# First mixture of experts: from every expert on every token to nine register-addressed spans of tokens sorted by expert

### What does this kernel compute?

```python
def _L0_ffn_ref(x, router_w, router_b, w1, b1, w2, b2):
    logits = jnp.einsum('bsd,de->bse', x, router_w) + router_b
    probs = jax.nn.softmax(logits, axis=-1)
    top1 = jnp.argmax(probs, axis=-1)
    out = jnp.zeros_like(x)
    for i in range(E):                      # E = 8
        h = jnp.einsum('bsd,df->bsf', x, w1[i]) + b1[i]     # 128 -> 1024
        a, g = jnp.split(h, 2, axis=-1)
        y = jnp.einsum('bsh,hd->bsd', a * jax.nn.sigmoid(g), w2[i]) + b2[i]   # 512 -> 128
        out = out + jnp.where((top1 == i)[..., None], y, 0.0)
    return out

x = x + _L0_xattn_ref(...)
x = x + _L0_ffn_ref(_layernorm(x, axis=-1), ...)
x = x + _L1_attn_ref(...)
```

### Which lines change?

- All 256 tokens of a core are treated as one list sorted by chosen expert. The router's choice of both streams is counted by small matmuls against a triangular matrix, which gives each token its slot; a one-hot 128x256 matrix per stream (`place`) gathers the tokens into sorted order by a matmul (`xT`).
- Each of the 12 weight blocks of an expert set (4 gate, 4 value, 4 output) is run over nine spans of 128 columns: expert 0 at column 0, experts 1 to 7 where their tokens begin, and one further span for the one expert whose tokens may be more than 128. A later span writes over what an earlier one wrote past its own tokens. The begins are made on VectorE, and TensorE loads them into registers; the moving operand and the PSUM destination of eight of the nine spans are at register addresses. The weights of the further span are copied by ScalarE from a register address (`spare_w`).
- The biases come from bf16 matmuls of three parts against the one-hot choice in sorted order, and the results are put back by transposes of `place` (`back`) and two matmuls per stream.
- Both streams meet in this stage: stream 0 runs the sorted part, stream 1 only its router and its way back. TensorE waits for all expert weights before the first span. The router's logits are computed from the raw tokens and corrected for mean and deviation afterwards. Two small loads (`pairs`, `slots`) and three rearranging ones are added, and the 64+128 columns of expert biases leave the `cols` load. `TURNS` and `HUMS` are recorded anew.

```diff
+            sp.dma_start(Sorted.raw[:, 0, :], io["pairs"]).then_inc(pairs_raw_in, 16)
+            sp.dma_start(Sorted.slots, io["slots"]).then_inc(slots_in, 16)
...
+            sp.wait_ge(pairs_split, 2 * PARTS - 1)
+            for k in range(PARTS):
+                sp.dma_start(Sorted.pairs_bf[k * E0:(k + 1) * E0, :].rearrange("e (q c) -> e q c", c=FLAT),
+                             Sorted.raw_bf[:, k, :]).then_inc(pairs_in, 16)
...
+        def expert_w(e, part, b):
+            a = e * X0 + {"gate": 256 * b, "value": 256 * b + 128, "out": 2 * F0 + 128 * b}[part]
+            return w("L0f_x", a, a + 128) if e < E0 else Sorted.spare_w[:, a - E0 * X0:a - E0 * X0 + 128]
+        def pair_bias(part, b):
+            a = {"gate": 256 * b, "value": 256 * b + 128, "out": 2 * F0}[part]
+            return Sorted.pairs_bf[:, a:a + 128]
+        def windows(begins):
+            return [(0, slice(0, S)), (E0, bass.ds(begins[0], S))] + [(e, bass.ds(begins[e], S)) for e in range(1, E0)]
+        def sorted_pe(pe, at, z):
+            if z.i:
+                enter(pe, z)
+                pe.wait_ge(*at("x_done", 0))
+                pe.wait_ge(rows_in, 16)
+                a, _ = RAT["L0f_rb"]
+                nc.tensor.matmul(z.bank[0][:, 0:E0], ones[:, :], w("L0f_rw"), start=True, stop=True)
+                nc.tensor.matmul(z.bank[0][:, E0:2 * E0], ones[0:1, 0:128], rows[0:1, a:a + E0], start=True,
+                                 stop=True).then_inc(slot_psum, 1)
+                yield
+            enter(pe, z)
+            pe.wait_ge(*at("x_done", 0))
+            nc.tensor.transpose(z.bank[2][:, 0:128], z.x, ident).then_inc(z.sem["xnT_psum"], 1)
+            yield
+            yield from hums(z, 1, 4)
+            pe.wait_ge(*at("xnT_ready", 1))
+            nc.tensor.matmul(z.bank[3][:, 0:E0], z.xnT, w("L0f_rw"), start=True, stop=True).then_inc(z.sem["r_psum"], 1)
+            yield
+            if z.i:
+                yield from return_pe(pe, z)
+                return
+            yield from hums(z, 1, 4)
+            pe.wait_ge(*at("r_step", 8))
+            nc.tensor.matmul(slots_psum, ones_bf[:, :], below[:, 0, :, :], start=True, stop=False)
+            pe.wait_ge(*streams[1].at("L0_ffn")("r_step", 7))
+            nc.tensor.matmul(slots_psum, ones_bf[:, :], below[:, 1, :, :], start=False, stop=False)
+            nc.tensor.matmul(slots_psum, before_bf, picks[:, :, 0:E0], start=False, stop=True).then_inc(slot_psum, 1)
+            yield
+            for other in streams:
+                ins = nc.tensor.matmul(z.bank[2][0:PARTS * E0, TOKENS + other.i * S:TOKENS + (other.i + 1) * S],
+                                       picks[:, other.i, :], ident_bf, start=True, stop=True)
+            ins.then_inc(sorted_psum, 1)
+            yield
+            yield from hums(z, 1, 4)
+            for other in streams:
+                pe.wait_ge(*other.at("L0_ffn")("xn_ready", 1))
+                pe.wait_ge(placed, PLACED["place%d" % other.i])
+                ins = nc.tensor.matmul(streams[1].bank[3][:, 0:TOKENS], other.xn, Sorted.place[:, other.i, :],
+                                       start=(other.i == 0), stop=(other.i == NB - 1))
+            ins.then_inc(sorted_psum, 1)
+            for g in range(NB):
+                for other in streams:
+                    ins = nc.tensor.transpose(back_psum[:, (g * NB + other.i) * S:(g * NB + other.i + 1) * S],
+                                              Sorted.place[:, other.i, g * S:(g + 1) * S], ident)
+            ins.then_inc(sorted_psum, 1)
+            yield
+            pe.wait_ge(drawn, DRAWN["picks_T"])
+            for other in streams:
+                pe.wait_ge(drawn, DRAWN["place_bf%d" % other.i])
+                ins = nc.tensor.matmul(z.bank[2][0:PARTS * E0, 0:TOKENS], picks[:, other.i, :], Sorted.place_bf[:, other.i, :],
+                                       start=(other.i == 0), stop=(other.i == NB - 1))
+            ins.then_inc(sorted_psum, 1)
+            yield
+            yield from hums(z, 1, 3)
+            pe.wait_ge(placed, PLACED["begins"])
+            _, from_ = nc.values_load_multi_w_load_instructions(
+                begins[0:1, 0:E0], engines=[mybir.EngineType.PE], min_val=0, max_val=TOKENS,
+                skip_runtime_bounds_check_because="they are counts of the 256 tokens, made on the chip from one-hot rows")
+            gates_ps, values_ps, out_ps = z.bank[0], z.bank[1], streams[1].bank[2]
+            first, *others = windows(from_)
+            def window_pe(dst, part, b, window):
+                e, at_ = window
+                ins = nc.tensor.matmul(dst[:, at_], expert_w(e, part, b), Sorted.xT[:, at_], start=True, stop=True)
+                if e == E0 - 1:
+                    ins.then_inc(z.sem["f_psum"], 1)
+            def bias_block_pe(b):
+                for part, at_ in (("gate", 0), ("value", TOKENS)):
+                    ins = nc.tensor.matmul(bias_psum[b][:, at_:at_ + TOKENS], pair_bias(part, b), Sorted.expert_of, start=True,
+                                           stop=True)
+                return ins
+            pe.wait_ge(drawn, DRAWN["xT"])
+            pe.wait_ge(zero_set, 1)
+            for come in experts_in:
+                pe.wait_ge(come, 16)
+            for b in range(NBLK):
+                if b:
+                    pe.wait_ge(biased, 2 * b - 1)
+                window_pe(gates_ps, "gate", b, first)
+                if b == 0:
+                    window_pe(values_ps, "value", b, first)
+                pe.wait_ge(drawn, DRAWN["w%d" % b])
+                for n, window in enumerate(others):
+                    if b == 0 and n == 4:
+                        yield
+                        pe.wait_ge(drawn, DRAWN["expert_of"])
+                        pe.wait_ge(pairs_in, 16 * PARTS)
+                        bias_block_pe(0).then_inc(sorted_psum, 1)
+                    window_pe(gates_ps, "gate", b, window)
+                yield
+                if b:
+                    pe.wait_ge(biased, 2 * b)
+                    window_pe(values_ps, "value", b, first)
+                for window in others:
+                    window_pe(values_ps, "value", b, window)
+                yield
+                if b == 0:
+                    pe.wait_ge(placed, PLACED["begin"])
+                    for k in range(1, NBLK):
+                        ins = bias_block_pe(k)
+                    ins.then_inc(sorted_psum, 1)
+                    yield
+            pe.wait_ge(*at("f_ready", NBLK - 1))
+            pe.wait_ge(drawn, DRAWN["back"])
+            for e, at_ in [first] + others:
+                if e == E0:
+                    pe.wait_ge(drawn, DRAWN["w_out"])
+                for b in range(NBLK):
+                    if (e, b) == (0, NBLK - 1):
+                        pe.wait_ge(*at("f_ready", NBLK))
+                    ins = nc.tensor.matmul(out_ps[:, at_], expert_w(e, "out", b), Sorted.hT[:, b, at_], start=(b == 0),
+                                           stop=(b == NBLK - 1))
+            ins.then_inc(z.sem["ye_psum"], 1)
+            yield
+            yield from hums(z, 1, 3)
+            pe.wait_ge(drawn, DRAWN["yT"])
+            for g in range(NB):
+                nc.tensor.transpose(y_psum[g], Sorted.yT[:, g, :], ident).then_inc(sorted_psum, 1)
+            yield
+            yield from return_pe(pe, z)
+        def return_pe(pe, z):
+            y = z.bank[3][:, 0:D]
+            pe.wait_ge(drawn, DRAWN["yT"])
+            nc.tensor.matmul(y, Sorted.picks_T[:, z.i, :], pair_bias("out", 0), start=True, stop=False)
+            yield
+            yield from hums(z, 2, 3)
+            pe.wait_ge(placed, PLACED["y0"])
+            nc.tensor.matmul(y, Sorted.back[:, 0, z.i, :], Sorted.y[:, 0, :], start=False, stop=False)
+            pe.wait_ge(drawn, DRAWN["y1"])
+            nc.tensor.matmul(y, Sorted.back[:, 1, z.i, :], Sorted.y[:, 1, :], start=False, stop=True).then_inc(z.sem["y_psum"], 1)
+            yield
...
+        def sorted_act(act, at, z):
+            if z.i:
+                act.wait_ge(slot_psum, 1)
+                nc.scalar.activation(router_c[:, 0, :], z.bank[0][:, 0:E0], ACT.Identity, scale=-1.0)
+                nc.scalar.copy(router_c[:, 1, :], z.bank[0][:, E0:2 * E0]).then_inc(router_set, 1)
+                yield
+            flip_act(act, at, z, z.xnT)
+            yield
+            if z.i:
+                return
+            def drawn_act(name, wait, dst, src):
+                act.wait_ge(sorted_psum, SORTED_PSUM[wait])
+                nc.scalar.copy(dst, src).then_inc(drawn, 1)
+            def spare_act(a, n):
+                at_, _ = WAT["L0f_x"]
+                nc.scalar.copy(Sorted.spare_w[:, a:a + n], w_all[:, bass.ds(from_ + (at_ + a), n)]).then_inc(drawn, 1)
+            drawn_act("picks_T", "picks_T", Sorted.picks_T.rearrange("p z s -> p (z s)"), z.bank[2][0:PARTS * E0, TOKENS:2 * TOKENS])
+            yield
+            for i in range(NB):
```

(249 more changed lines are left out.)

180 lines of the change are left out of this document (68 added, 112 removed), and 42 rows, old and new, of tables (COLS, TURNS).

### What does the profiler show before the change?

One profiled execution on the slowest core, in us unless ns is written; L12 is line 12 of the kernel. 1 busy time (PEld: TensorE's weight loads), 2 busy tenths in 40 slices (PEclk: granted clock), 3 DMA queues, 4 the chain that ended last, 5 costly groups with the idle time before them and its releaser, 6 DMA issues.

```text
span 243.2 us, 5749 instructions; the slowest of 8 cores (242.3 to 243.2 us)
## 1 busy us (share of the span) xinstructions
PE 229.8 (95%) x2169; PEld 175.6 (72%) x2169; DVE 162.4 (67%) x538; ACT 140.3 (58%) x402; POOL 39.6 (16%) x92
## 2 busy tenths in 40 slices
PE   7989899999999999799999999889999998989996
PEld 3456467899999985475787645546887874759995
DVE  5275996656876658977853456988599245667555
ACT  3555573678878925786845334856258565326331
POOL 3063500000000011003013231001434320110000
PEclk9999999999999999999999999899999999999999
DMA  6999999600000029200000000000000000000000
GB/s 135 331 304 334 324 312 332 224 0 0 3 1 4 0 65 375 81 3 3 3 4 0 3 0 0 0 3 0 4 0 3 0 3 0 1 0 4 0 3 22
DMA packets 3921, 17.52 MB, mean 72 GB/s; under 512 B 563, under 2 KB 1459, under 8 KB 3126
## 3 DMA queue, kind: packets, MB, share of 16 engines
q1 hardware_dynamic: 3894, 17.16, 21.9%
HBM read 17.02 MB, written 0.13 MB: 71 GB/s over the span
## 4 chain that ended last, share of the span: by engine, by line
PE 67%; DVE 18%; ACT 4%; issue 4%; DMA 3%; POOL 2%; SPq 1%; DVEq 0%; ACTq 0%; POOLq 0%
PE ps L960 9%; PE ps L934 9%; PE ps L961 9%; PE ps L548 5%; PE ps L540 4%; DVE smx L619 4%; DVE p L623 3%; PE ps L430 3%; DMA small<-in_small 3%; PE ps L442 2%; PE ps L1419 2%; PE ps L506 2%; POOL rstd L411 2%; PE ps L1407 2%; PE ps L1172 1%
## 5 line engine op out<-in xcount | busy, mean ns | idle before, releaser
L411 POOL TENSOR_TENSOR rstd<-mv,neghalf 128x1 f32<-128x1 f32 x34 | 18.7, 551 | 146.5 <-DVE mv L407 140.7
L960 PE MATMUL ps<-xnT,w_all 128*128 128x128 f32 x192 | 37.9, 279 | 0.0
L961 PE MATMUL ps<-xnT,w_all 128*128 128x128 f32 x192 | 37.1, 275 | 0.0
L934 PE MATMUL ps<-w_all,hT 128*128 128x128 f32 x192 | 30.2, 276 | 0.0
L960 PEld LDWEIGHTS ps<-xnT,w_all 128*128 128x128 f32 x192 | 29.2, 192 | 0.9 <-issue 0.4
L961 PEld LDWEIGHTS ps<-xnT,w_all 128*128 128x128 f32 x192 | 29.1, 192 | 0.0
L1000 ACT ACTIVATE sg<-ps,gate_half 128x128 f32<-128x128 f32 x64 | 24.1, 377 | 8.6 <-PE ps L961 8.1
L430 PE MATMUL ps<-zeros_bf 128*128 128x512 bf16 x93 | 28.5, 382 | 0.0
L934 PEld LDWEIGHTS ps<-w_all,hT 128*128 128x128 f32 x192 | 25.6, 192 | 0.4 <-DVE acc L1105 0.4
L1058 DVE SCALAR_TENSOR_TENSOR hT<-sg,val 128x128 f32<-128x128 f32 x64 | 16.8, 287 | 11.3 <-ACT val L1001 11.0
L1001 ACT ACTIVATE val<-ps,cols 128x128 f32<-128x128 f32 x64 | 24.2, 379 | 0.0
(11 more groups left out here) (307 smaller groups left out, 432.4 us busy)
## 6 DMA issues: line engine op xcount, KB each, us to landing
w_all<-in_w SPq DMA_DIRECT2D x4, 1536.0 KB, 17.9
w_all<-in_w SPq DMA_DIRECT2D x1, 3076.0 KB, 11.0
w_all<-in_w SPq DMA_DIRECT2D x1, 2048.0 KB, 30.3
w_all<-in_w SPq DMA_DIRECT2D x5, 256.0 KB, 22.8
w_all<-in_w SPq DMA_DIRECT2D x1, 768.0 KB, 27.8
w_all<-in_w SPq DMA_DIRECT2D x1, 512.0 KB, 6.4
wide_bias<-in_wide_bias SPq DMA_DIRECT2D x1, 384.0 KB, 7.0
wt<-in_qw SPq DMA_DIRECT2D x1, 384.0 KB, 23.1
```

Source lines behind the costliest of these rows:

```text
L411: nc.gpsimd.tensor_tensor(z.rstd, z.mv[:, 1:2], neghalf[:, :], ALU.pow).then_inc(z.sem["rstd"], 1)
L934: ins = nc.tensor.matmul(z.bank[3][:, 0:D], z.hT[:, e % 2, b, :], m.weights(i, "out"), start=(b == 0), stop=(b == m.nb - 1))
L960: nc.tensor.matmul(gate_ps, m.weights(j, "gate"), z.xnT, start=True, stop=True)
L961: nc.tensor.matmul(value_ps, m.weights(j, "value"), z.xnT, start=True, stop=True).then_inc(z.sem["f_psum"], 1)
```

### How long did it take before?

| what | value |
|---|---|
| time, median of 3 runs | 245.4 us |
| profiled execution, slowest core, span | 243.2 us (cores 242.3 to 243.2) |
| TensorE busy | 229.8 us, 95% |
| VectorE / ScalarE busy | 162.4 us, 67% / 140.3 us, 58% |
| granted TensorE clock, mean of each core | 0.993 to 1.000 |

### Faster or slower?

The kernel now needs 2.5% more time.

The kernel after takes 251.55 us (median of 4 runs, 249.71 to 253.31) against 245.24 us before. The ratio is 1.025, with a 95% interval of 1.017 to 1.032: slower, though whether by more than 2% stays unclear, where 238.4 us and faster were forecast. The ratios here leave out executions in which one die ran slower, so a ratio can differ from that of the medians. The profiled execution is the one of 249.71 us. In it the slowest core (core 5) spans 247.9 us and the other seven 243.0 to 244.3 us.

A forecast was written before the change was run, and what follows sets the result against it. TensorE was taken to bound the mixture: 18.8 us of its work go, about 2 us and waiting come back, so samples are ready 8.5 us earlier; less 1.5 us allowance, 7 us gained: 238.4 us, range 234 to 245.

The forecast's parts named there:

- everything behind the mixture is unchanged and follows directly: In the stages after the mixture: nothing changes, so the 7 us gained in the mixture carry through to 238.4 us.
- an allowance of 1.5 us: In the mixture: 1.5 us taken off the 8.5 us gain for a lower TensorE clock after the thin entry, or register arithmetic.
- 192 less 108 matmuls: In the mixture: matmuls of 0.224 us fall from 43 us to 24.2 us, so 18.8 us of TensorE work go.
- the matmuls and their handovers: In the mixture's spans: 24.2 us of matmuls, 1 us of bias work and 1 us of handovers, from 51.5 to near 77.7.
- 8.0 us between the start of the second sample's statistics and the first span: At the mixture's entry: from 43.51 us, router steps, slot sums, placing, gather and begins run until the spans start at 51.5.
- The way back: At the mixture's end: halving, transposing, copying, putting back and the residual, five dependent steps, 3 us, both samples ready at 80.7.
- one way to a slower kernel: In TensorE's queue: register addresses for 96 spans raise a span from 0.22 to 0.35 us; 12.5 us come back, about 249 us.

### Why was the prediction wrong?

The kernel was forecast at 238.4 us and takes 251.55 us. The main cause is not the sorted mixture but what was recorded anew with it: the interleaving of the two streams' steps, and the places of TensorE's filler matmuls, in the nine stages behind the mixture. With the order and fillers of the kernel before put back there, and the sorted mixture kept, the kernel takes 238.36 us. With the new order and fillers put behind the old mixture, the kernel before slows by a ratio of 1.034. The order is the larger part (put back alone: 244.2 us), and the fillers have to fit the order (put back alone: 250.75 us).

- The step that failed is the sentence that everything behind the mixture is unchanged and follows directly. The change replaced the recorded order and fillers for all stages. The nine later stages last 159.9 us instead of 151.3 on the median core. Layer 2's self-attention is the worst, with 30.5 us for 24.6. At full clock it still takes 27.2 us: over the same 10 us TensorE works 7.4 us with the new order and fillers and 8.9 with the old, VectorE 8.3 and 9.3. One place shows how. In the new order TensorE makes half of one stream's score matmuls ahead of the other stream's query projection. ScalarE, whose next step needs the projection, stands idle for 1.79 us, and an exponential behind it starts 2.54 us after its input is ready; with the old order it is 1.15 us. The Trainium skill (TensorE: Matmul & The Clock Gate, Architectural detail) says that ScalarE and VectorE work strictly first in, first out. By that rule a step of one stream that is queued ahead of a ready step of the other keeps it waiting. The trace agrees: the input was ready at 148.80 us, and ScalarE idled until 149.66 for the step ahead of it.
- A lower clock was foreseen, but in the mixture, and only as part of an allowance of 1.5 us. Through the entry of the mixture, where TensorE works 1.10 of 2.00 us at the thinnest, the granted clock stays at 1.00. It falls later: on the slowest core it is at 0.50, the 1.2 GHz level, from 152 us on for some 13 us, after TensorE had worked 0.96 of 2.00 us. The Trainium skill (TensorE: Matmul & The Clock Gate, What's actually happening) calls the throttled state the default, which activity releases. The trace agrees only in part: the fall follows a thin stretch, but core 7 worked 0.53 of 2.00 us and kept 1.00. Layer 2's self-attention is 31.6 us long on the slowest core and 27.2 us on core 7. Since the slowest core sets the time, a fall on any of eight cores counts: the slowest core's later stages take 5.9 us more than those of core 7. In the two executions of 253.2 and 253.3 us the slowest core's mean clock is lower still, 0.945 against 0.958 in the profiled one.
- The forecast took off TensorE work for 192 less 108 matmuls of 0.224 us. That held. A 5 us stretch holds 47 matmul records at full clock after, and 47 or 48 before, and the matmuls and their handovers run from 52.2 to 79.5 us, 27.3 us where 26.2 were forecast.
- The forecast put 8.0 us between the start of the second sample's statistics and the first span, for router, slots, gather and begins. It took 7.3 us, from 44.91 to 52.22. The sample arrived 1.4 us later than before on the median core (44.7 against 43.3 us), in stages ahead of the mixture whose order was recorded anew too; no term of the sum had that.
- The way back was put at 3 us and took 2.7 (79.5 to 82.2). The mixture ends 7.2 us earlier on the median core; 8.5 had been forecast, 7 after the allowance.
- The forecast named one way to a slower kernel: that address arithmetic would stretch a span matmul to 0.35 us. It did not. The arithmetic is there, 48 fused register operations of mostly 46 ns in TensorE's weight-load queue, but the median matmul record is 275 ns, as before, and in the 27.3 us of the spans TensorE is idle for only 0.7. So that forecast of a slower kernel, at about 249 us, came near the measured time for another reason.

That the sorted mixture with the old order behind it lands on 238.36 us, beside the 238.4 forecast, is in part luck: the allowance of 1.5 us was for a lower clock or register arithmetic, neither of which cost anything in the mixture, and the late arrival of 1.4 us took its place.

What stays open: what each difference in the order costs was not isolated by runs of its own, the late arrival in the stages ahead of the mixture was read from the timelines only, and what decides whether the clock falls after a thin stretch is not shown.

### What carries over to other kernels?

When a kernel's engines run a recorded interleaving, a change to one stage that records all of it anew is two changes: compare the length of every other stage as well, stage by stage, before the new algorithm is blamed. Keep the old order and fillers wherever the code is the same; here that turns 251.55 us into 238.36. Fillers belong to one order: here the old fillers on the new order left the kernel at 250.75 us, and the new ones on the old order at 244.2.

### What did the runs show of the hardware?

- Matmuls with register addresses ran at the rate of static ones: 47 records in 5.00 us, against 47 or 48 in the kernel before. The address operations took mostly 46 ns each beside the matmuls. Loading eight begins took 781 ns in TensorE's queue, and loading one value 467 ns in ScalarE's.
- Cores that run the same program in the same execution part ways at the clock. After about as thin a stretch one core fell to 0.50 and another kept 1.00, and layer 2's self-attention lasts from 27.2 to 31.6 us on the eight cores, whose mean clocks run from 0.958 to 0.992. Even with the old order and fillers one core of eight fell to 0.50 in that stage.
- A fall costs less than the clock ratio suggests: with the old order and the new fillers, cores at a mean of 0.978 and 0.979 span 242.2 and 242.3 us against 238.3 us at 0.999, some 4 us, where the missing 0.022 of 242.2 us would be 5.3 us by estimate. Why was not tested.
